# Two narrow attentions: VectorE's keeps moved to the next slot, scores turned four pairs behind, input parts doubled, output product halved

**Profile.** The page is one execution under the profiler, slowest core; times in us unless marked ns, Lnnn a source line. Parts: engine busy times, 40 slices in busy tenths (PEclk is TensorE's granted clock), DMA queues, the critical chain, the costliest instruction groups (busy, mean ns, idle before and its releaser), DMA issues.

```text
span 1289.4 us, 25716 instructions
## 1 busy us (share of the span) xinstructions
PE 1062.1 (82%) x8996; PEld 832.5 (65%) x8996; DVE 902.5 (70%) x2203; ACT 686.1 (53%) x1475; POOL 204.2 (16%) x353
## 2 busy tenths in 40 slices
PE   1899999999997589999869930958999986875997
PEld 1788888888885467777544410846777765654886
DVE  4687778778765478788554689347887876886665
ACT  2586576576565255555553767214555554342443
POOL 1000000000000154444200220003333323220000
PEclk9899999999999699999979975979999997996999
DMA  8000000000003000000000000010000001000000
GB/s 326 1 2 1 0 0 0 0 0 0 0 1 116 0 2 2 2 2 2 2 1 0 0 1 0 0 66 1 2 2 2 2 2 66 1 0 1 17 17 33
DMA packets 6224, 21.57 MB, mean 17 GB/s; under 512 B 1408, under 2 KB 3712, under 8 KB 5120
## 3 DMA queue, kind: packets, MB, share of 16 engines
q1 hardware_dynamic: 6144, 20.48, 4.2%
HBM read 18.38 MB, written 2.10 MB: 16 GB/s over the span
## 4 chain that ended last, share of the span: by engine, by line
PE 54%; DVE 23%; issue 12%; ACT 6%; DVEq 3%; DMA 1%; POOL 0%; SPq 0%; ACTq 0%; POOLq 0%
PE bank L499 22%; PE duo L499 7%; PE duo L688 4%; PE duo L578 4%; DVE peaks L1379 3%; PE duo L815 3%; DVE rowmax L1296 3%; PE bank L624 2%; PE bank L712 2%; ACT hi L1023 2%; PE bank L508 2%; DVE gate L1513 1%; PE bank L603 1%; DVE q L1388 1%; DVE p L1309 1%
## 5 line engine op out<-in xcount | busy, mean ns | idle before, releaser
L1379 DVE TENSOR_REDUCE peaks<-duo 128x4 f32<-128x1024 f32 x128 | 155.9, 1218 | 35.1 <-PE duo L688 35.0
L1016 ACT ACTIVATE pT<-duo 128x1024 f32<-128x1024 f32 x128 | 131.3, 1025 | 86.6 <-PE duo L694 81.1
L993 ACT ACTIVATE p<-duo,rowmax 128x128 f32<-128x128 f32 (+1 forms) x256 | 106.2, 425 | 112.7 <-DVE rowmax L1296 111.8
L1296 DVE TENSOR_REDUCE rowmax<-duo 128x1 f32<-128x128 f32 (+1 forms) x256 | 78.9, 351 | 44.2 <-PE duo L578 43.8
L688 PE MATMUL duo<-hi,q 32*128 32x256 f32 x512 | 81.3, 332 | 26.6 <-DVE peaks L1379 17.4
L1773 POOL TENSOR_SCALAR q_shift<-hi,top_rows 128x256 fp32r<-128x256 f32 x64 | 58.8, 919 | 261.9 <-ACT hi L1023 261.9
L508 PE MATMUL bank<-ident,wide_xn 128*128 128x128 f32 x160 | 31.0, 334 | 74.5 <-DVE wk_lo L1249 27.2
L815 PE MATMUL duo<-downT_w,up 128*128 128x256 f32 x192 | 43.1, 388 | 52.6 <-DVE up L1542 52.6
L688 PEld LDWEIGHTS duo<-hi,q 32*128 32x128 f32 x512 | 51.9, 187 | 47.6 <-issue 22.7
L1023 ACT ACTIVATE hi<-bank 128x512 fp32r<-128x512 f32 x64 | 38.3, 599 | 82.5 <-PE bank L499 82.5
L694 PE MATMUL duo<-q,hi 32*128 32x256 f32 x512 | 79.8, 329 | 1.6 <-DVE q_shift L1397 1.4
(11 more groups left out here) (287 smaller groups left out, 3185.8 us busy)
## 6 DMA issues: line engine op xcount, KB each, us to landing
x<-in_x SPq DMA_DIRECT2D x1, 2048.0 KB, 8.1
ctxT<-in_ctxT SPq DMA_DIRECT2D x1, 2048.0 KB, 8.5
expertT_w<-in_expertT SPq DMA_DIRECT2D x1, 2048.0 KB, 7.8
c_tok<-in_c_tok SPq DMA_DIRECT2D x1, 2048.0 KB, 8.3
out<-y SPq DMA_DIRECT2D x4, 512.0 KB, 2.9
wq<-in_wq SPq DMA_DIRECT2D x1, 1024.0 KB, 10.1
wk<-in_wk SPq DMA_DIRECT2D x1, 1024.0 KB, 12.1
wv<-in_wv SPq DMA_DIRECT2D x1, 1024.0 KB, 14.4
```

Of the source, the lines that this page charges most:

```text
L993: last = act.activation(a.p[:, h % a.p_ring, col:col + nk], bank[SCORES_IN[h]][:, col:col + nk], ACT.Exp, bias=rowmax[:, h, qt:qt + 1], ac ...
L1016: act.activation(a.pT[:, g % 4, :], duo[1][:], ACT.Exp).then_inc(s.exp, 1)
L1296: last = dve.tensor_reduce(rowmax[:, h, qt:qt + 1], bank[SCORES_IN[h]][:, col:col + nk], AX, ALU.max, negate=True)
L1379: dve.tensor_reduce(a.peaks[:, g // 2 % 2, g % 2 * 2:g % 2 * 2 + 2, :].rearrange("p i q -> p (i q)"), duo[0][:].rearrange("p (q k) -> p q ...
```

**Timings so far.**

| | us |
|---|---|
| median of 3 runs (lowest to highest) | 1293.64 (1288.68 to 1293.76) |
| profiled execution: its own time / its span | 1291.5 / 1289.4 |
| TensorE busy in the span | 1062.1 (82%) |
| VectorE busy | 902.5 (70%) |
| ScalarE busy | 686.1 (53%) |
| GpSimd busy | 204.2 (16%) |

**Task.**

```python
x = x + attn0(layernorm(x))                  # 16 heads of 64, causal
x = x + xattn(layernorm(x), ctx)             # 16 heads of 16: the first narrow attention
x = x + ffn(layernorm(x))                    # quantised
x = x + attn1(layernorm(x))                  # 16 heads of 16: the second narrow attention
x = x + clusters(layernorm(x), ctx)
x = x + experts(layernorm(x))
# a narrow attention
q, k, v = src_q @ Wq.T, src_kv @ Wk.T, src_kv @ Wv.T
attn = softmax(q @ k.T / sqrt(16))           # per head
out  = (attn @ v) @ Wo.T                     # + bo in the first
```

**Change tried.** The table of jobs is laid out anew. VectorE keeps the jobs of the slot before (`late_jobs`), but for `oT`, which it keeps in the same slot; ScalarE no longer keeps `v0`. `oT` gets a place of its own in the second half of bank 4, and `v0`, `v1`, `o0`, `o1` share a bank with the `nm` job of their slot. The turned scores come four pairs behind and not three, and `weigh` moves to the even slots. The input is normalised a tile at a time, further ahead, into parts that are doubled (the second pair lies over the raw key weights). The output product is two jobs of one token tile each, added to x and measured apart; the aggregation of the statistics of 14 tiles comes at the very end.

```diff
-NARROW_JOBS = {0: (("nm3", -1), ("oT1", -1), ("t1", 0)), 1: (("v0", 0),), 2: (("nm0", 0), ("oT2", -1), ("t2", 0)), 3: (("v1", 0),),
-               4: (("nm1", 0), ("oT3", -1), ("t3", 0)), 5: (("xT", 1), ("mixT", -1)), 6: (("nm2", 0), ("oT0", 0), ("t0", 1)),
-               7: (("o", -1),)}
+NARROW_JOBS = {0: (("xT", 1), ("nm3", -1), ("v0", 0)), 1: (("oT1", -1), ("t2", 0)), 2: (("nm0", 0), ("o0", -2)),
+               3: (("oT2", -1), ("t3", 0)), 4: (("nm1", 0), ("o1", -2)), 5: (("oT3", -1), ("t0", 1)),
+               6: (("mixT", -1), ("nm2", 0), ("v1", 1)), 7: (("oT0", 0), ("t1", 1))}
+PARTNERS = ("v0", "v1", "o0", "o1")
+FROM, TO = -2, 10
-LAG = 3
+LAG = 4
...
+def late_jobs(b, slot):
+
+    return narrow_jobs(b, slot - 1) if slot else narrow_jobs(b - 1, PAIRS - 1)
...
-    g = b * PAIRS + slot - 5
-    return g // 2 if slot % 2 and 0 <= g < B * PAIRS else None
+    g = b * PAIRS + slot - 6
+    return g // 2 if slot % 2 == 0 and 0 <= g < B * PAIRS else None
...
+    def place(name, k):
+
+        return bank[5 + k][:, S:2 * S] if name in PARTNERS else bank[4][:, S:2 * S] if k == 3 else bank[5 + k]
...
             def begin(name, b):
                 k, n = nth_job(name, b)
-                if n:
-                    pe.wait_ge(s.kept[k], n)
-                return bank[5 + k]
+                if BEGINS[name, b]:
+                    pe.wait_ge(s.kept[k], BEGINS[name, b])
+                return place(name, k)
...
                 pe.wait_ge(s.exp, 2 * n + 2)
                 if n:
                     pe.wait_ge(s.weighed, n)
+                    pe.wait_ge(s.kept[3], n)
...
-                    for tt in range(TT):
-                        last = product(to[:, tt * D:(tt + 1) * D], of_chunk(a.mix_parts, slice(tt * P, (tt + 1) * P)),
-                                       of_chunk(a.wo_parts, slice(0, D)))
+                    tokens = slice(int(name[1]) * P, (int(name[1]) + 1) * P)
+                    last = product(to, of_chunk(a.mix_parts, tokens), of_chunk(a.wo_parts, slice(0, D)))
...
-            for b in range(-1, B + 1):
+            for b in range(FROM, TO):
                 for slot in range(PAIRS):
-                    g = pair_at(b, slot)
+                    g, late = pair_at(b, slot), late_jobs(b, slot)
+                    for name, of in late:
+                        if name[:2] == "nm":
+                            keep(name, of)
                     if g is not None:
                         maxima(g)
-                    if b == B and slot == 3:
-                        dve.drain()
-                        aggregate(range(NT - TT))
-                    for name, of in narrow_jobs(b, slot):
+                    if slot in (3, 5) and 0 <= b + 2 < B:
+                        last = normalise_tile(b + 2, slot // 2 - 1)
+                        if slot == 5:
+                            last.then_inc(s.xn, 1)
+                    now = [job for job in narrow_jobs(b, slot) if job[0][:2] == "oT"]
+                    for name, of in now + [job for job in late if job[0][:2] not in ("oT", "nm")]:
                         keep(name, of)
-                    if slot == 4 and b < B - 1:
...
+                    if slot == 7 and 0 <= b - 2 < B:
+                        tile_stats(b - 2, 0)
+                    if slot == 1 and 0 <= b - 3 < B:
+                        tile_stats(b - 3, 1)
...
+            tile_stats(B - 1, 1)
+            dve.drain()
+            aggregate(range(NT - TT))
```

More of the change, by code:

```diff
@@ L152, in tile, with numbered @@
     return (g if m >= 0 else g - 1, m % FT) if there else None
-NARROW_JOBS = {0: (("nm3", -1), ("oT1", -1), ("t1", 0)), 1: (("v0", 0),), 2: (("nm0", 0), ("oT2", -1), ("t2", 0)), 3: (("v1", 0),),
-               4: (("nm1", 0), ("oT3", -1), ("t3", 0)), 5: (("xT", 1), ("mixT", -1)), 6: (("nm2", 0), ("oT0", 0), ("t0", 1)),
-               7: (("o", -1),)}
+NARROW_JOBS = {0: (("xT", 1), ("nm3", -1), ("v0", 0)), 1: (("oT1", -1), ("t2", 0)), 2: (("nm0", 0), ("o0", -2)),
[3 more added lines that the diff above has]
+FROM, TO = -2, 10
 PAIRS = H // 2
-LAG = 3
+LAG = 4
 def narrow_jobs(b, slot):
     return [(name, b + d) for name, d in NARROW_JOBS[slot] if 0 <= b + d < B]
-NARROW_NUMBER = {job: n for n, job in enumerate(job for b in range(-1, B + 1) for slot in range(PAIRS) for job in narrow_jobs(b, slot))}
+def late_jobs(b, slot):
+    return narrow_jobs(b, slot - 1) if slot else narrow_jobs(b - 1, PAIRS - 1)
+def numbered():
+    number, begins, ends, turn = {}, {}, {}, 0
+    made = [0] * 4
+    for b in range(FROM, TO):
+        for slot in range(PAIRS):
+            partner = None
+            for name, of in narrow_jobs(b, slot):
+                if name[:2] == "oT":
+                    k = 3
+                elif name in PARTNERS and partner is not None:
+                    k = number[partner][0]
+                else:
+                    k, turn = turn, (turn + 1) % 3
+                number[name, of] = k, made[k]
+                begins[name, of] = begins[partner] if name in PARTNERS and partner is not None else made[k]
+                made[k] += 1
+                ends[name, of] = made[k]
+                if name in PARTNERS and partner is not None:
+                    ends[partner] = made[k]
+                if name[:2] == "nm":
+                    partner = name, of
+    return number, begins, ends
+NARROW_NUMBER, BEGINS, ENDS = numbered()
 def nth_job(name, b):
-    n = NARROW_NUMBER[name, b]
-    return n % 3, n // 3
+    return NARROW_NUMBER[name, b]
 def pair_at(b, slot, lag=0):
@@ L287, in narrow_weights @@
         w.q = sb(f"wq{n}", [P, DC, H * PAD], F32, where)
+        with ExitStack() as overlaid:
+            w.xn_odd = [sb(f"xn_{part}{n}_odd", [P, DC, S], F32R, overlaid) for part in ("hi", "lo")]
         w.k = sb(f"wk{n}", [P, DC, H * PAD], F32, where)
@@ L291, in narrow_weights, with narrow_buffers @@
         return w
-    def narrow_buffers(n, where):
+    def narrow_buffers(n, w, where):
         a = Attention()
@@ L307, in narrow_buffers @@
         a.xn = wide_xn[0]
-        a.xn_parts = [sb(f"xn_{part}{n}", [P, DC, S], F32R, where) for part in ("hi", "lo")]
-        a.src_parts = [a.xn_parts] * 2
+        a.src_parts = a.xn_parts = [[sb(f"xn_{part}{n}", [P, DC, S], F32R, where) for part in ("hi", "lo")], w.xn_odd]
         return a
@@ L348, in build_in @@
     with ExitStack() as here:
-        a1 = narrow_buffers(0, here)
+        a1 = narrow_buffers(0, w1, here)
         a1.src_parts = [[sb(f"src_{part}{u}", [P, DC, S], F32R, here) for part in ("hi", "lo")] for u in range(2)]
@@ L356, in build_in @@
     with ExitStack() as here:
-        a2 = narrow_buffers(1, here)
+        a2 = narrow_buffers(1, w2, here)
     for w in (w1, w2):
@@ L418, in attention_sems @@
         s.made, s.kept = ([sem(f"{what}{k}_{n}") for k in range(2)] for what in ("job_made", "job_kept"))
-        s.xn, s.src, s.bias, s.hi, s.masked = (sem(f"{m}_{n}") for m in ("xn", "src", "bias", "hi", "masked"))
+        s.xn, s.bias, s.hi = (sem(f"{m}_{n}") for m in ("xn", "bias", "hi"))
         s.scores, s.rowmax, s.exp, s.inv, s.norm = (sem(f"{m}_{n}") for m in ("scores", "rowmax", "exp", "inv", "norm"))
         s.xn_hi = sem(f"xn_hi_{n}")
-        s.mix_hi, s.w_hi, s.w_lo = sem(f"mix_hi_{n}"), sem(f"w_hi_{n}"), sem(f"w_lo_{n}")
-        s.src_hi = sem(f"src_hi_{n}")
+        s.mix_hi = sem(f"mix_hi_{n}")
         s.turned_p, s.pT, s.pv, s.mix = (sem(f"{m}_{n}") for m in ("turned_p", "pT", "pv", "mix_kept"))
@@ L428, in narrow_sems @@
         s = Attention()
-        s.made, s.kept = ([sem(f"n_{what}{k}_{n}") for k in range(3)] for what in ("made", "kept"))
-        s.xn, s.xn_hi, s.mix_hi, s.src_hi, s.src, s.bias = (sem(f"n_{m}_{n}") for m in ("xn", "xn_hi", "mix_hi", "src_hi", "src", "bias"))
+        s.made, s.kept = ([sem(f"n_{what}{k}_{n}") for k in range(4)] for what in ("made", "kept"))
+        s.xn, s.xn_hi, s.mix_hi = (sem(f"n_{m}_{n}") for m in ("xn", "xn_hi", "mix_hi"))
+        if n == 1:
+            s.src_hi, s.src, s.bias = (sem(f"n_{m}_{n}") for m in ("src_hi", "src", "bias"))
         s.w_hi, s.w_lo, s.hi, s.k_ones = (sem(f"n_{m}_{n}") for m in ("w_hi", "w_lo", "hi", "k_ones"))
@@ L720, in job @@
             def job(name, b):
-                to, src = begin(name, b), a.src_parts[b % 2]
+                to, src, xn = begin(name, b), a.src_parts[b % 2], a.xn_parts[b % 2]
                 if name == "xT":
@@ L727, in job @@
                     cols = slice(int(name[1]) * P, (int(name[1]) + 1) * P)
-                    product(to[:, 0:S], of_chunk((w.q_hi, w.q_lo), cols), of_chunk(a.xn_parts, slice(0, S)))
+                    product(to[:, 0:S], of_chunk((w.q_hi, w.q_lo), cols), of_chunk(xn, slice(0, S)))
                     if cross:
@@ L1019, in keep @@
                 k, n = nth_job(name, b)
-                frm = bank[5 + k]
+                frm = place(name, k)
                 if name[0] == "t":
@@ L1023, in keep @@
```

(56 more changed lines are left out.)

**Effect.** New time over old: 1.0209, so slower.

The kernel became slower: 1317.25 us median of 4 runs (1315.53 to 1324.08) against 1291.85 us for the kernel before, a ratio of 1.0209 with a 95% interval of 1.0164 to 1.0254. The forecast was 1269 us.

A forecast was written before the change was run, and what follows sets the result against it. TensorE was taken to set the pace, with a floor near 21.7 us per batch. 1.9 us over about 15 batches in both stages gives 28.5 us: 1293.6 - 28.5 + 4 for stage ends = 1269 us, range 1257 to 1286.

The forecast's parts named there:

- the number of matmuls stays: TensorE in the narrow attentions: the change leaves the matmul count as it was; no time was added for it.
- The waits: Exchanges inside one slot between VectorE, ScalarE and TensorE (0.63, 0.60, 0.44 us); removing them was to gain 1.9 us per batch.
- The floor of 21.7 us: TensorE's work per batch in the narrow attentions, once estimated waiting is taken from the 23.93 us a batch takes.
- the 2.2 us of waiting: TensorE's estimated waiting per batch: 1.5 us of idle time, the rest hidden under modelled ends of pipelined matmuls.
- a few were forecast to stay: Waits left because VectorE is 90% full, mostly in slots with both an input or mixture half and a v copy.
- 0.6 us was forecast: VectorE's added work per batch, the copy of v0 and some split instructions: 19.1 to 19.7 us.
- The way to the other side that was named: TensorE waits about 1 us for late-released banks in each batch's two heaviest slots: 1297 us; slower given 0.07.
- The extra slot for the row shift: Turned scores one pair further back give the row shift another slot; the lag adds about 1 us at stage ends.
- The stage ends: Ends of both attention stages: aggregation of 14 tiles (1.04 us) now last, plus about 1 us lag; 4 us in all.

**Why the prediction was wrong.**

The kernel was forecast to fall from 1293.6 to 1269 us; it rose from 1291.85 to 1317.25 us. **The main cause is that the turned scores, moved from three to four pairs behind, came to lie on the same two 32-row groups of TensorE as the new scores, so that the two streams took turns.** The 16 matmuls of a slot's scores rose from 0.67 to 1.14 us, 3.76 us per batch of eight slots. With the pairs of half the tiles exchanged, so that only the row groups differ, the changed kernel took 1256.04 us, 36 us less than the kernel before and 61 us less than the change as it was made. With the same clash put into the kernel before alone, it took 1329.72 us, 37 us more.

The Trainium skill, "TensorEngine Tiling (Array Packing)", section "Key Properties", says that different tiles of the array can load weights and multiply in parallel, and its list under "Available Configurations" has four row tiles of 32 rows. The traces agree: on four row groups old and new matmuls start within 0.01 us of each other in the burst of the kernel before (0.04 us in one of the changed kernel with the lag of three), on two they follow one another.

Point by point:

- **The step that failed: "the number of matmuls stays"**, from which TensorE's work was taken as unchanged at 21.7 us per batch, with about 1 us at each stage end as the only price of the longer lag. The number did stay, at 8996, but the time of TensorE depends on which of them run side by side: its busy time rose from 1062.1 to 1114.2 us. What the sum lacked is 3.76 us per batch. The mean durations hide it: the turned matmuls that multiply `q` and `hi` had a mean of 329 ns before and 280 ns after, shorter in the slower kernel. What shows it is the start times.
- **The waits were removed, as forecast, and the gain was under-sized.** With the clash taken out, a batch takes 21.72 us against 23.93 us: 2.21 us gained where 1.9 us was forecast, and 1256.04 us is even a little faster than the range that was stated (1257 to 1286 us). The floor of 21.7 us was met to 0.02 us partly by luck: of the 2.2 us of waiting behind it, 1.5 us were read from TensorE's idle time, and no row gave the rest. In the changed kernel the balance per batch is 2.21 us gained and 3.76 us lost, 1.55 us more.
- **VectorE left no waits, where a few were forecast to stay.** Its busy time with the pairs apart, 22.34 us in 25, is 19.4 us per batch, 0.3 us above before where 0.6 us was forecast, and TensorE was left without a wait. The way to the other side that was named, 1297 us because TensorE waits for banks that VectorE releases late, is not what happened either: the changed kernel is 20 us beyond it and has no such wait among TensorE's in its steady batches.
- **The extra slot for the row shift was right.** With the lag put back to three alone the changed kernel took 1308.99 us: the burst was short again, but every second one waited for VectorE's row shift, and a batch took 24.37 us, longer than the 23.93 us of the kernel before.
- **The stage ends were forecast the wrong way.** 4 us were set down as their price. With the pairs apart, sixteen batches at 2.21 us less make 35.4 us, but the two narrow attentions together, from the aggregation ahead of each to that of its last two tiles, became 40.9 us shorter (446.1 to 405.2 us). So their starts and ends gave back about 5.5 us by this estimate; which part of them did is not shown. The aggregation does stand at the end, with 1.17 us. That the whole kernel gained only 36 us is due to some 4 us outside the two attentions; 3.1 us of them lie ahead of the first, where the kernel with the lag of three, the same code up to there, shows none, and the cause is open.

**What to carry to other kernels.**

Where small matmuls run side by side on row groups, a lag between two streams is also a choice of row groups: check for each slot which groups the two streams fall on, since an even lag over pairs that alternate between two halves puts both on one half. Count time on TensorE by the start times of a stretch, from its first matmul to the first of the next job, not by the number or the mean of the matmuls. A busy share of 100% says that no wait is left, not that the work is as short as it can be; compare the time of a batch.

**What the runs showed that was not expected.**

TensorE is shown busy for 25.00 of 25 us both in the changed kernel and with the row groups apart, at the same clock, while a batch takes 25.48 us in one and 21.72 us in the other; the matmuls recorded in the stretch, 287 and 328, tell them apart.

Half of the row groups did not cost twice the time: 16 matmuls took 1.14 us on two groups and 0.67 us on four, a factor of 1.7. The start times show why. In both bursts the first step, from one set of starts to the next, takes 0.22 us, and from the last start to the next job it is about 0.2 us. Only the steps between, of 0.12 us each, differ in number: two on four row groups, six on two.

The same clash is worth less where there are waits to hide it: 3.76 us per batch in the kernel whose TensorE never waits, 2.13 us in the kernel before.
